# Expert layers: turned first layer with streamed weights, split second layer, batched routing comparisons

### What does this kernel compute?

```python
xf = layernorm(x).reshape(-1, 256)              # 4096 tokens
probs = softmax(xf @ router_w.T)                # 8 experts
top_w, top_idx = top_k(probs, 2)
top_w = softmax(top_w)
combine = sum(one_hot(top_idx, 8) * top_w[..., None], axis=1)
h = silu(einsum('td,efd->tef', xf, w1))         # w1: 8 x 1024 x 256
y = einsum('tef,edf->ted', h, w2)               # w2: 8 x 256 x 1024
y = y * expert_scale[None, :, None]
x = x + einsum('te,ted->td', combine, y)
```

### Which lines change?

The first expert layer is turned: chunks of w1 are the stationary operand and the turned rows the moving one, so that the hidden values come out turned and their transposes go. w1 no longer lies in SBUF; the w1 of each tile's expert (1 MB) is loaded per tile into one of two buffers over the place of x. w2 takes the early load. The second layer is split: hidden values and w2 are each kept as a rounded part and a remainder in F32R, and three products stand for one. ScalarE therefore does each Silu twice and VectorE subtracts. ScalarE rounds w2 and GpSimd subtracts for its remainder during routing. The rows of t+1 are now turned between the first layer of t and the second of t-1; the order of gathers and adds on GpSimd is kept. The tiles are 71. In routing, the logits are computed turned, four windows at a time, and turned back; the comparisons are made eight blocks at a time, in bf16, and the token number is carried as a row number and a block number.

```diff
 TILES = (WINDOWS * P * TOPK + EXPERTS * (P - 1)) // P
-TILES += TILES % 2
+PAIRS = TILES // 2
...
+                def low_weights(which):
+                    for f in which:
+                        pool.wait_ge(high_ready, f + 1)
+                        nc.gpsimd.tensor_tensor(w2_low[:, f, :].bitcast(F32R), w2_low[:, f, :], w2_high[:, f, :], ALU.subtract).then_inc(low_ready, 1)
+
+                low_weights(range(FC // 2))
...
-                for n in range(WINDOWS * TOPK):
-                    b, k = divmod(n, TOPK)
-                    if n >= LIST_BUFS:
-                        pool.wait_ge(list_added, n - LIST_BUFS + 1)
-                    nc.gpsimd.tensor_scalar(is_tile[:, n % LIST_BUFS, :], w["tile_no"][:, 0:TILES], place[:, 1, k, b:b + 1], w["token"][:, b:b + 1],
-                                            ALU.is_equal, ALU.mult).then_inc(is_tile_ready, 1)
+                for j in range(batches):
+                    size = [P, BATCH, TILES]
+                    pool.wait_ge(same_ready, j + 1)
+                    nc.gpsimd.tensor_tensor(is_tile[:, j * BATCH:(j + 1) * BATCH, 1, :], same[:, j % 2 * BATCH:j % 2 * BATCH + BATCH, :],
+                                            w["block_no"][:, j * BATCH:(j + 1) * BATCH].unsqueeze(2).broadcast_to(size), ALU.mult).then_inc(far_marked, 1)
+                low_weights(range(FC // 2, FC))
...
-                        for c in range(DC):
-                            mm = nc.tensor.matmul(logits_ps[:, b - 2, :], xT[:, (b - 2) % ahead, c, :], w["router"][:, c, :], start=(c == 0), stop=(c == DC - 1))
+                    mm = nc.tensor.matmul(turned_logits_ps[:], w["router"][:, c, :], xT[:, n % 2, :], start=(c == 0), stop=(c == DC - 1))
...
+                w2_loads.wait(act)
+                for f in range(2):
+                    nc.scalar.copy(w2_high[:, f, :], w2_low[:, f, :]).then_inc(high_ready, 1)
...
+                for f in range(3, FC):
+                    nc.scalar.copy(w2_high[:, f, :], w2_low[:, f, :]).then_inc(high_ready, 1)
+                for j in range(batches):
+                    act.wait_ge(same_ready, j + 1)
+                    nc.scalar.activation(is_tile[:, j * BATCH:(j + 1) * BATCH, 0, :], same[:, j % 2 * BATCH:j % 2 * BATCH + BATCH, :], ACT.Copy,
+                                         scale=w["row_no"][:]).then_inc(rows_marked, 1)
...
-                for n in range(WINDOWS * TOPK):
...
-                    v.tensor_scalar(is_place[:, n % LIST_BUFS, :], w["tile_no"][:], place[:, 0, k, b:b + 1], None, ALU.is_equal).then_inc(is_place_ready, 1)
+                for j in range(batches):
...
+                    v.tensor_tensor(same[:, j % 2 * BATCH:j % 2 * BATCH + BATCH, :], w["tile_no"][:, 0:TILES].unsqueeze(1).broadcast_to(size),
+                                    place_of(1, j).unsqueeze(2).broadcast_to(size), ALU.is_equal).then_inc(same_ready, 1)
+                    size = [P, BATCH, P]
+                    v.tensor_tensor(is_place[:, j % 4 * BATCH:j % 4 * BATCH + BATCH, :], w["tile_no"][:].unsqueeze(1).broadcast_to(size),
+                                    place_of(0, j).unsqueeze(2).broadcast_to(size), ALU.is_equal).then_inc(is_place_ready, 1)
...
+            def wait(eng, of, count):
+
+                if not isinstance(count, int) or count > 0:
+                    eng.wait_ge(of, count)
...
+                def load_w1(i, k):
+                    t = 2 * i + k
+                    e = sp.value_load(tile_off[0:1, bass.ds(t, 1)], min_val=0, max_val=EXPERTS - 1)
+                    wait(sp, h_full, 2 * t - 2)
+                    sp.dma_start(w1[:, k, :, :], w["w1"][:, :, bass.ds(e * HID, HID)]).then_inc(w1_loaded[k], 16)
...
                 def gather(t):
-                    if t >= 2:
-                        pool.wait_ge(rT_ready, t - 1)
+                    wait(pool, share_ready, t - 1)
                     pool.indirect_dma_start(rows[:, t % 2, :], None, table, bass.IndirectOffsetOnAxis(take[:, t:t + 1], 0)).then_inc(loaded[t % 2], 16)
...
                 def hidden_layer(i, k):
                     t = 2 * i + k
-                    e = expert(t)
+                    pe.wait_ge(w1_loaded[k % 2], 16 * (i + k // 2) + 16)
                     pe.wait_ge(rT_ready, t + 1)
                     for half in range(2):
-                        if k:
-                            pe.wait_ge(h_ready, 2 * t + half - 1)
-                        for c in range(DC):
-                            mm = nc.tensor.matmul(h_ps[half][:], rowsT[:, k % 2, c, :], w1[:, c, bass.ds(e * HID + half * 512, 512)], start=(c == 0), stop=(c == DC - 1))
+                        wait(pe, h_ready, 2 * t + half - 1)
+                        for f in range(4):
+                            for c in range(DC):
+                                at = half * HALF + f * P
+                                mm = nc.tensor.matmul(h_ps[half][:, f * P:(f + 1) * P], w1[:, k % 2, c, at:at + P], rowsT[:, k % 2, c, :],
+                                                      start=(c == 0), stop=(c == DC - 1))
                         mm.then_inc(h_full, 1)
...
-                def output_layer(i, k, first=False):
+                def output_layer(i, k):
                     t = 2 * i + k
-                    e = expert(t)
-                    if not first:
-                        pe.wait_ge(y_ready, t)
+                    e = pe.value_load(tile_off[0:1, bass.ds(t, 1)], min_val=0, max_val=EXPERTS - 1)
+                    wait(pe, y_ready, t - 1)
                     for f in range(FC):
                         if f % 4 == 0:
-                            pe.wait_ge(hT_ready, 2 * t + f // 4 + 1)
-                        mm = nc.tensor.matmul(y_ps[:], hidT[:, f, :], w2[:, f, bass.ds(e * D, D)], start=(f == 0), stop=(f == FC - 1))
+                            pe.wait_ge(hid_ready, 2 * t + f // 4 + 1)
+                        at = bass.ds(e * D, D)
+                        for n, (h, v) in enumerate(((hid_high, w2_high[:, f, at]), (hid_low, w2_high[:, f, at]), (hid_high, w2_low[:, f, at].bitcast(F32R)))):
+                            mm = nc.tensor.matmul(y_ps[k % 2][:], h[:, k % 2, f, :], v, start=(f == 0 and n == 0), stop=(f == FC - 1 and n == 2))
                     mm.then_inc(y_full, 1)
 
-                def tile(i, k, first=False):
+                def tile(i, k, more):
                     hidden_layer(i, k)
-                    output_layer(i, k - 1, first)
-                    turn_rows(i, k + 1)
-                    turn_hidden(i, k)
+                    if more:
+                        turn_rows(i, k + 1)
+                    output_layer(i, k - 1)
...
+                        high = hid_high[:, k % 2, 4 * half:4 * half + 4, :].rearrange("p f t -> p (f t)")
+                        nc.scalar.activation(high, h_ps[half][:], ACT.Silu)
+                        wait(act, hid_ready, 2 * t + half - 1)
+                        nc.scalar.activation(hid[:, half, :], h_ps[half][:], ACT.Silu).then_inc(h_ready, 1)
...
+                        nc.vector.tensor_tensor(low, hid[:, half, :], high, ALU.subtract).then_inc(hid_ready, 1)
```

More of the change, by code:

```diff
@@ L1080, with moe_blocks @@
 TILES = (WINDOWS * P * TOPK + EXPERTS * (P - 1)) // P
-TILES += TILES % 2
+PAIRS = TILES // 2
+HALF = HID // 2
 ROW = D + EXPERTS
-LIST_BUFS = 3
-def moe_blocks(nc, core, w, loads, w1_loads, out):
+BATCH = 8
+def moe_blocks(nc, core, w, loads, w2_loads, out):
     local = ExitStack()
@@ L1119, in moe_blocks @@
             xn = rsb("xn", [P, WINDOWS, ROW])
-            ahead = 3
-            xT = rsb("xT", [P, ahead, DC, P])
+            space = rsb("space", [P, 7 * WINDOWS * EXPERTS])
             shape = [P, WINDOWS, EXPERTS]
-            prob, t8 = (rsb(n, shape) for n in ("prob", "t8"))
-            spans = chosen[:].rearrange("p t e -> p (t e)")
             per = WINDOWS * EXPERTS
+            xT = space[:, 0:2 * TOK].rearrange("p (n t) -> p n t", t=TOK)
+            turned_logits = space[0:EXPERTS, 2 * TOK:3 * TOK]
+            prob, t8, run0, run1 = (space[:, k * per:(k + 1) * per].rearrange("p (b e) -> p b e", e=EXPERTS) for k in range(4))
+            listed, empty, far = (space[:, 4 * per + k * TILES:4 * per + (k + 1) * TILES] for k in range(3))
+            spans = chosen_space[:].rearrange("p t e -> p (t e)")
             hot1, hot2 = (spans[:, k * per:(k + 1) * per].rearrange("p (b e) -> p b e", e=EXPERTS) for k in range(2))
             hot = prob
-            run = [rsb(f"run{i}", shape) for i in range(2)]
+            run = [run0, run1]
             c1 = dict(zip(("best", "total", "p1", "p2", "first", "gap"), core.tmp))
@@ L1133, in moe_blocks @@
             slot_i = spans[:, 2 * per:2 * per + TOPK * WINDOWS].bitcast(I32).rearrange("p (k b) -> p k b", k=TOPK)
-            halves = [run[1][:].rearrange("p b e -> p (b e)")[:, i * 4 * WINDOWS:(i + 1) * 4 * WINDOWS] for i in range(2)]
+            halves = [run[1].rearrange("p b e -> p (b e)")[:, i * 4 * WINDOWS:(i + 1) * 4 * WINDOWS] for i in range(2)]
```

(183 more changed lines are left out.)

133 lines of the change are left out of this document (59 added, 74 removed).

### What does the profiler show before the change?

How to read it: one execution, slowest core, us unless ns; L and a number is a source line. 1 busy time by engine, 2 the same in 40 slices (tenths; PEclk the granted TensorE clock), 3 DMA queues, 4 the chain that set the end, 5 groups by cost and what they waited for, 6 DMA issues and landing times. The chain is left out here.

```text
span 3092.5 us, 49836 instructions
## 1 busy us (share of the span) xinstructions
PE 2743.0 (89%) x15780; PEld 1875.2 (61%) x15781; DVE 1538.0 (50%) x3354; ACT 1168.5 (38%) x4438; POOL 904.5 (29%) x928
## 2 busy tenths in 40 slices
PE   6888879889889979999999997988888699999998
PEld 3555545545468767777776775444446566666665
DVE  5556566666653335444545445767774522222222
ACT  3344446565642224333443334656554011111111
POOL 2343333243322202221222112323321533333332
PEclk8989989999999989999999999999997599999999
DMA  4000000000000010000000003000005211111111
GB/s 161 0 0 0 0 21 11 20 10 10 10 1 0 0 31 1 0 0 0 0 0 0 0 0 129 21 15 8 8 8 162 65 32 31 31 31 31 31 31 26
DMA packets 60189, 72.43 MB, mean 23 GB/s; under 512 B 13408, under 2 KB 52192, under 8 KB 59616
## 3 DMA queue, kind: packets, MB, share of 16 engines
q0 software_dynamic: 16000, 27.57, 4.6%
q1 hardware_dynamic: 44128, 44.09, 4.4%
HBM read 53.55 MB, written 18.09 MB: 23 GB/s over the span
## 5 line engine op out<-in xcount | busy, mean ns | idle before, releaser
L648 ACT ACTIVATE l1a_probs<-l1a_score,l1a_negmax 128x144 f32<-128x144 f32 x512 | 187.1, 383 | 336.1 <-DVE l1a_negmax L783 336.1
L1428 PE MATMUL tile_h<-moe_w,tile_rowsT 128*128 x576 | 267.8, 608 | 26.3 <-DVE tile_rowsT L1498 26.0
L1482 ACT ACTIVATE tile_hid<-tile_h 128x512 f32<-128x512 f32 x144 | 86.0, 597 | 531.5 <-PE tile_h L1428 531.5
L1450 PE MATMUL tile_y<-moe_w,tile_hidT 128*128 x1152 | 260.5, 379 | 0.6 <-DVE tile_hidT L1506 0.6
L1513 DVE TENSOR_SCALAR tile_res<-tile_y,tile_share 128x256 f32<-128x256 f32 x72 | 34.8, 484 | 452.4 <-PE tile_y L1450 452.4
L1450 PEld LDWEIGHTS tile_y<-moe_w,tile_hidT 128*128 128x128 f32 x1152 | 219.1, 190 | 60.6 <-issue 34.8
L1400 POOL DMA_INDIRECT out<-tile_res,moe_put x72 | 114.3, 1588 | 418.4 <-DVE tile_res L1513 418.4
L400 POOL TENSOR_TENSOR l1x_probs<-l1x_probs,l1x_rinv 128x512 f32<-128x512 f32 x128 | 133.1, 1040 | 299.5 <-DVE l1x_rinv L797 299.5
L398 POOL TENSOR_TENSOR l1a_mem_probs<-l1a_probs,l1a_rinv 128x64 f32<-128x64 f32 x128 | 37.4, 292 | 612.5 <-DVE l1a_rinv L799 612.3
L648 ACT ACTIVATE l1x_probs<-l1x_score,l1x_negmax 128x128 f32<-128x128 f32 x512 | 180.5, 375 | 91.7 <-DVE l1x_negmax L783 91.7
L648 ACT ACTIVATE l0x_probs<-l0x_score,l0x_negmax 128x128 f32<-128x128 f32 x512 | 180.5, 375 | 90.2 <-DVE l0x_negmax L783 90.0
(11 more groups left out here) (302 smaller groups left out, 6779.8 us busy)
## 6 DMA issues: line engine op xcount, KB each, us to landing
moe_w<-in_moe_w POOLq DMA_DIRECT2D x8, 1024.0 KB, 14.6
moe_w<-in_moe_w SPq DMA_DIRECT2D x8, 1024.0 KB, 12.8
moe_table<-route_xn SPq DMA_DIRECT2D x1, 4224.0 KB, 14.2
l0x_ctx<-in_ctx SPq DMA_DIRECT2D x8, 512.0 KB, 3.7
l1x_ctx<-in_ctx SPq DMA_DIRECT2D x8, 512.0 KB, 3.7
out<-x_res SPq DMA_DIRECT2D x1, 4096.0 KB, 14.2
x_res<-in_x SPq DMA_DIRECT2D x1, 3584.0 KB, 16.3
l0x_mask_words<-in_key_mask SPq DMA_DIRECT2D x8, 256.0 KB, 3.8
```

Source lines behind the costliest of these rows:

```text
L648: nc.scalar.activation(probs[:, s % held, n, :], score[s % ring][:, n, 0:keys], ACT.Exp, bias=negmax[:, s % held, n:n + 1], accum_out=rsum ...
L1428: mm = nc.tensor.matmul(h_ps[half][:], rowsT[:, k % 2, c, :], w1[:, c, bass.ds(e * HID + half * 512, 512)], start=(c == 0), stop=(c == DC ...
L1450: mm = nc.tensor.matmul(y_ps[:], hidT[:, f, :], w2[:, f, bass.ds(e * D, D)], start=(f == 0), stop=(f == FC - 1))
L1482: nc.scalar.activation(hid[:, half * 512:(half + 1) * 512], h_ps[half][:], ACT.Silu).then_inc(h_ready, 1)
```

### How fast was the old version?

| | |
|---|---|
| median of 3 runs | 3099.46 us (3098.52 to 3099.89) |
| the profiled execution | 3094.36 us |
| its span | 3092.5 us |
| mean granted TensorE clock | 0.955 |
| busy PE / DVE / ACT / POOL | 89% / 50% / 38% / 29% |
| routing block, from the first xn to the first gather | 2357.7 to 2457.3 us |
| the single comparisons of the lists in it | 2415.9 to about 2454 us |
| granted clock 2380 to 2455 us | 0.50 |
| granted clock 2500 to 2900 us | 1.00, PE busy 191 of 200 us |

### Did it help?

Run time went up by 5.8%.

| | before | after |
|---|---|---|
| median | 3098.99 us (3097.49 to 3099.89, 4 runs) | 3277.53 us (3265.66 to 3291.34, 4 runs) |
| ratio to before | | 1.0578, 95% interval 1.0536 to 1.0620 |
| span of the profiled execution | 3092.5 us | 3276.4 us |
| first xn of the routing to first gather | 99.6 us | 110.9 us |
| first gather to the end | 635.2 us | 803.9 us |

The spans differ by 183.9 us: 168.7 in the tile loop, 11.3 in the routing, 3.9 ahead of it. So nearly all of the loss is in the loop, which the change was to relieve.

A forecast was written before the change was run, and what follows sets the result against it. The tile loop was to bound the kernel, as a ring through GpSimd's add and gather at 8.9 us a tile. 3099 + 16 (ring) + 10 (streaming) - 8 = about 3117 us; predicted 3115 us, range 3075 to 3170.

The forecast's parts named there:

- a ring: Tile loop: gather issued behind the last result's add, rows needed after one 3.8 us first layer; TensorE waits 1.8 us.
- The split second layer: TensorE, per tile: 24 single-pass products of 256 columns, 2.9 us where 16 records took 3.6.
- the turned first one: TensorE, per tile: first layer of 32 records with own weight loads, 0.12 us each, 3.8 us against 3.4.
- TensorE alone: Tile loop: TensorE's own work, including 0.23 us for turning rows, would need about 7.0 us a tile.
- The outcome named as the strongest on the other side: Tile loop: gather gets ahead, TensorE sets 7.1 us pace, about 2985 us; faster by over 0.2% given 0.22.
- the sum of the ring: Tile loop: 5.62 + 0.23 + 3.04 = 8.9 us a tile, 71 tiles 632 us, 16 us more.
- the 10 us put down for streaming: Tile loop: streaming 1 MB a tile beside gathers and adds costs 0.15 us a tile, 10 us.
- The second layer, put at 3.04 us: Ring's TensorE term: second layer to its modelled end, 3.04 us a tile.
- 0.12 us between products: TensorE's second layer: 24 single-pass products of 256 columns start 0.12 us apart.
- not 0.36: Ring, landing of rows to second layer: semaphore, then 0.23 us for turning the rows; no other term given.
- not 2.8: Ring's gather: the rows land 2.8 us after the gather's issue starts.
- The routing was to save 5 us: Routing: 38 us of comparisons become eight 2 us batches, GpSimd subtracts about 17 us behind; tiles start some 5 us sooner.

### Why the prediction had the right mechanism and missed the size

The kernel became slower, by 178.5 us, because the tile loop became a ring: with the rows of the next tile turned ahead of the second layer, that layer waits for a gather which GpSimd issues only behind the add of the last result. This was forecast, and it is the main cause. With the gather issued one tile earlier and nothing else changed the kernel took 2968.2 us in place of 3277.5; with TensorE's old order it took 3025.6 us. Loop periods in the traces: 8.55 us before, 11.06 after, 6.60 and 7.46 in these two.

What was said of TensorE's work held. The split second layer takes 2.87 us (forecast 2.9), the turned first one 3.57 (3.8), and TensorE alone 6.6 us a tile (7.0). The outcome named as the strongest on the other side, the gather out of the way and 2985 us, came true in kind once the gather was moved: 2968.2 us.

The step that failed was the sum of the ring, "8.9 us a tile, 71 tiles 632 us: 16 us more". With the 10 us put down for streaming the loop was to lose 26 us; it lost 168.7. In the trace from 2520 to 2940 us a tile took 11.08 us on average, 2.2 more than 8.9, and by the chain of waits the excess has three main parts:

- The second layer, put at 3.04 us, took 4.28 us on average. This is the largest miss. The forecast took its 0.12 us between products from a stretch at full clock. Here TensorE waited 2.2 us a tile for the gather (81.9 us in 38 tiles) and its granted clock fell to half in parts of the loop, 0.86 on average. Seven unused products in the wait brought it to 1.00, nearly every second layer to 3.14 us, and the kernel to 3201.8 us. So the wait was paid twice, and the second payment was worth 76 us.
- Between the landing of the rows and the second layer 1.06 us passed and not 0.36: turning the rows right after the wait took 0.49 us for 0.23, and TensorE then read the number of the tile's expert for 0.53 us, which the forecast had left out. In the kernel before such a read lay behind products still running; after the wait nothing runs. With the read moved ahead of the first layer the kernel took 3206.3 us, 71 less; a little over half of this was the read itself and the rest came through the clock, 0.88 for 0.86.
- The gather took 2.95 us on average in the ring, not 2.8.

These are not independent sums: filling the wait and moving the read each change how long TensorE idles, and their gains need not add.

Streaming, put at 0.15 us a tile or 10 us, was of about the right size: with only the first two loads of w1 kept, so that later tiles used other experts' weights, the kernel took 3265.3 us, 12 us less in the median and 20 us by the ratios to the kernel before. That is close to the changed kernel's own scatter of 3265.7 to 3291.3 us, so the runs fix its size no better.

The routing was to save 5 us and lost 11.3. The turned logits saved 5.8 us (from the first xn to the first reduction of the logits 38.5 us before, 32.7 after), and the batches took 22 us for 38. But ScalarE's rounding of w2, with the table load behind it, held up the exponential by 3.5 us, three VectorE operations of 0.42 us took 4.15, 4.60 and 4.63 us while GpSimd subtracted (12.1 us), and GpSimd's last four subtractions ended 18 us behind the batches, with four VectorE operations of the lists, stretched to 3.6 to 5.0 us beside them, ending 0.6 us later still. The forecast had GpSimd's last subtractions, at 17 us, and none of the rest. With each subtraction cut into eighths the three operations were short but the kernel, with the earlier gather, took 2966.0 us against 2968.2: GpSimd's longer tail took it back. The 3.9 us lost ahead of the routing were not looked into.

### What carries over to other kernels?

When work is reordered on one engine, walk the loop through all engines and look for the wait whose slack the order had made: here 5.5 us of result, add and gather had lain behind about 8 us of products, and one change on the engine that was left alone, the gather a tile earlier with the same two buffers, turned 5.8% slower into 4.3% faster. Once such a ring sets the pace, price its TensorE part at the clock that it will have, and count what follows a wait (reads of registers, products that start more slowly), as none of it shows in a trace where the engine is full.

### What did the hardware show that was not expected?

- Adding products can save time: 14 more records a tile took 76 us off, the granted clock going from 0.86 to 1.00. In one tile of the changed kernel 24 products took 4.65 us, in another 3.14.
- A VectorE operation of 0.42 us took up to 4.63 us beside GpSimd subtractions of 4.6 us, and at most 0.94 us beside pieces of an eighth. Operations on 71 columns, 0.2 us each in the kernel before, took 3.6 to 4.5 us in the same way.
- With the gather out of the ring, 1 MB of weights a tile (5.5 us from issue to landing), gathers and adds ran together at 197 GB/s over the loop, and the chain of waits showed no DMA.
